# An attention phase on one core: float32 probabilities times block-diagonal values, and a transposing DMA in place of TensorE transposes

## The chip, the cores and the metric

The kernel runs on one core of a Trainium2 chip. The metric is the device time of one execution in microseconds (us). A core has TensorE (PE, matmuls and, as PEld, weight loads), VectorE (DVE), ScalarE (ACT), GpSimd (POOL) and SyncE (SP, which here only issues DMAs); each works through its own list of instructions in order, and they wait for each other through semaphores. TensorE writes to PSUM, a memory of eight banks.

## What is computed

A block with adaptive layer norm: a segmented linear-memory attention (16 heads of width 16, segments of 64 tokens) and a mixture of experts. The change lies in the attention; the part of it that matters:

```python
for each segment of 64 tokens, each of 16 heads (dk = 16):      # 8 batches x 16 segments
    A_mem  = sigma(q) @ M / (sigma(q) . z + eps)
    scores = where(causal, -inf, q @ k.T / sqrt(dk))
    A_dot  = softmax(scores) @ v
    A      = beta * A_mem + (1 - beta) * A_dot
    M, z   = update(M, z, sigma(k), v)
x = x + gate * (A.reshape(tokens, 256) @ W_o.T)
h = layernorm(x) * (1 + cb) + sb                                 # router and experts follow
```

## The kernel before

The attention runs over 64 tiles. A tile is one segment of two batches: 128 tokens, 256 features. Most matrices are float32 in the reference; the kernel multiplies in half precision by splitting an operand into a high half (the rounded value) and a low half (the rest), and adds three products (`PARTS`).

What sets the order is a table, `program`: for every engine a list of (lag, stage). In round i an engine runs each stage of its list for tile i - lag, in the order of the list. So each engine has about a dozen or more tiles in flight, and in a steady round it works once through its whole list. The lags of different engines are not on one scale (stage h1t_rest has lag 7 on VectorE and takes what t1, lag 0 on TensorE, has written). The waits of a stage are those of `k.wait(name, back)`: until the stage that counts up `name` has done the tile `back` tiles earlier. `wait_banks` waits until a PSUM bank is free. `wait_apart` does the same through a separate semaphore.

The way of a tile through the part that the change touches:

- proj_qk (L557) and proj_v (L566) project. v_high (L587, ScalarE) and v_rest (L592, VectorE) write the values to `vs` as a high and a low half, in half precision, two heads beside each other and a column of ones behind them.
- SyncE's stack_high and stack_low copy the halves of q and k into `stk` (six DMAs, L474). scores (L619) gives the scores by query, from which row_max (L626, VectorE) takes the maxima. scores_by_key (L651, L655) gives the scores by key less the maxima.
- softmax_exp (L662, ScalarE) writes the probabilities to `sc` in float32. p_high (L667, ScalarE) and p_rest (L671, GpSimd) split them into `pT`, high and low, half precision.
- pv (L751, TensorE) multiplies: 48 matmuls. The two segments of a tile lie in the two halves of the partitions, and each half of the array's rows works for one, into banks D and E. The rows of the result are the queries of two heads.
- pv_den, pv_scale and pv_dve (L758, L763, L772, VectorE) divide by the sum of the probabilities, which came out of the column of ones, and move each head to its tokens in `att_o`: four products of 64 partitions.
- a_add (L780, GpSimd) adds the memory's part. a_high (L785, ScalarE) and a_rest (L789, GpSimd) split the sum into `ah`.
- a_trans (L795, TensorE, lag 6) transposes it by four half-precision transposes into bank A, and a_act (L801, ScalarE) copies it to `aT`. w_o (L807, TensorE, lag 6) multiplies by the output weights.
- resid, res_add, stats2 and the rest up to store, router and logit_copy do the residual, the second layer norm and the router's logits.

Every third round from 33 on, ScalarE and VectorE also convert a piece of the experts' weights (L74, L76) for the phase behind. After the 64 tiles come routing and the experts; nothing there is changed. The last tiles run in rounds that hold ever fewer stages (the tail).

## Time and profile before

| | |
|---|---|
| median of 3 runs | 1298.31 us (1295.48 to 1302.30) |
| the profiled execution | 1297.96 us |
| its span | 1296.1 us |
| mean granted TensorE clock | 0.943 of full speed |
| busy: PE, PEld | 1153.3 us (89%), 979.7 us (76%) |
| busy: DVE, ACT, POOL | 907.1 us (70%), 708.2 us (55%), 932.3 us (72%) |
| attention phase, first L557 to the last router matmul | about 45 to 668 us |

The span is the time between the first and the last instruction in the trace. A share of busy time over the whole span mixes the attention with the experts' phase, in which TensorE alone is the limit; so the attention is read in stretches of its own. In the rows further down, a duration of TensorE includes the time until the result has drained, which overlaps with the next piece; the distance between two starts is what a piece costs.

### The profile page before, as it was taken

The page shows a single profiled execution, that of the slowest core. Times are in us where ns is not written, and L with a number is a line of the kernel's source. Part 1 is how long each engine was busy: PE and PEld are TensorE (multiplying, and loading weights), DVE is VectorE, ACT ScalarE, POOL GpSimd, SP SyncE. Part 2 cuts the span into 40 slices and gives each one's busy share as a digit, 9 for nine tenths or more (in the row PEclk, how much of TensorE's full clock was granted, in tenths as well). Part 3 has the DMA queues.
Part 4 walks back from the last instruction along what each step waited for, and adds up shares of the span by engine and source line. Part 5 has one row for each costly group of instructions (what it writes and reads, how often), then busy time and mean ns, then how long its engine had stood idle before and what let it go on. Part 6 is the DMA issues. An engine that isn't in the chain of part 4 may idle for free. (4 is left out here: it accounts for less than half of the span.)

```text
span 1296.1 us, 53596 instructions
## 1 busy us (share of the span) xinstructions
PE 1153.3 (89%) x19576; PEld 979.7 (76%) x19576; DVE 907.1 (70%) x2489; ACT 708.2 (55%) x1393; POOL 932.3 (72%) x989
## 2 busy tenths in 40 slices
PE   4699999999999989999723799999999999999995
PEld 1477778888777777777513688888888888888884
DVE  3699989999899999999888644444444444444442
ACT  2477888888788888888534233333333333333331
POOL 3269989999899998989831466666666666667653
PEclk8799999999899999999755899999999999999998
DMA  8323444334333333333345698999889898888870
GB/s 224 88 63 82 115 115 118 100 97 120 97 102 112 108 105 106 108 100 104 109 125 167 130 132 138 131 136 135 132 135 134 132 138 138 133 134 138 132 110 1
DMA packets 201704, 153.07 MB, mean 118 GB/s; under 512 B 101658, under 2 KB 179570, under 8 KB 201330
## 3 DMA queue, kind: packets, MB, share of 16 engines
q0 software_dynamic: 32592, 56.75, 28.8%
q1 hardware_dynamic: 160770, 81.89, 25.4%
q10 hardware_dynamic: 8096, 11.01, 3.4%
q8 instruction: 171, 2.80, 1.0%
q14 instruction: 75, 0.61, 0.2%
HBM read 63.58 MB, written 44.04 MB: 83 GB/s over the span
## 5 line engine op out<-in xcount | busy, mean ns | idle before, releaser
L1299 PE MATMUL psum<-xT,xall 128*128 128x256 f16 x3408 | 384.9, 273 | 13.7 <-DMA xT<-grow 13.7
L1299 PEld LDWEIGHTS psum<-xT,xall 128*128 x3408 | 334.1, 98 | 53.3 <-issue 14.0
L1361 POOL DMA_INDIRECT out<-late,sidx x142 | 226.8, 1597 | 165.9 <-DVE late L1350 98.8
L1307 ACT ACTIVATE sg<-psum 128x512 f32<-128x512 f32 x142 | 84.8, 597 | 280.9 <-PE psum L1299 280.9
L1312 DVE SCALAR_TENSOR_TENSOR late<-psum,sg 128x512 f32<-128x512 f32 x142 | 98.1, 691 | 184.2 <-ACT sg L1307 184.2
L1279 POOL DMA_INDIRECT grow<-moe_rows,gidx x142 | 146.3, 1030 | 85.6 <-issue 42.7
L1333 PE MATMUL psum<-w2s,hT 128*128 x1704 | 197.7, 273 | 2.8 <-DVE w2s L1387 2.6
L1333 PEld LDWEIGHTS psum<-w2s,hT 128*128 128x128 f16 x1704 | 166.6, 98 | 22.7 <-issue 3.4
L1323 DVE TENSOR_TENSOR hT<-late,hT 128x512 f16<-128x512 f32 x142 | 98.4, 693 | 98.7 <-ACT hT L1319 98.7
L1319 ACT ACTIVATE hT<-late 128x512 f16<-128x512 f32 x142 | 89.4, 630 | 111.7 <-DVE late L1312 111.0
L671 POOL TENSOR_TENSOR pT<-sc,pT 128x1024 f16<-128x1024 f32 x64 | 136.5, 2133 | 8.7 <-ACT pT L667 8.6
L557 PE MATMUL psum<-h1T,wqkv 128*128 128x128 f16 x1536 | 97.4, 220 | 0.9 <-DVE h1T L549 0.9
L557 PEld LDWEIGHTS psum<-h1T,wqkv 128*128 128x128 f16 x1536 | 91.9, 99 | 2.8 <-DVE h1T L549 1.1
L626 DVE TENSOR_REDUCE mx<-psum 128x16 f32<-128x1024 f32 x64 | 77.9, 1218 | 11.3 <-PE psum L619 10.4
L662 ACT ACTIVATE sc<-psum 128x1024 f32<-128x1024 f32 x64 | 65.6, 1025 | 22.4 <-PE psum L655 22.1
L772 DVE TENSOR_TENSOR att_o<-psum,rr 64x128 f32<-64x128 f32 x256 | 73.9, 289 | 5.0 <-DVE rr L763 0.2
L816 POOL TENSOR_TENSOR xall<-xall,gat 128x256 f32<-128x256 f32 x64 | 46.7, 730 | 39.2 <-DVE gat L813 39.2
L651 PE MATMUL psum<-stk 112*64 112x64 f16 x2048 | 59.2, 201 | 14.4 <-DVE vp L698 10.8
L667 ACT ACTIVATE pT<-sc 128x1024 f16<-128x1024 f32 x64 | 67.7, 1057 | 2.0
L651 PEld LDWEIGHTS psum<-stk 112*64 112x64 f16 x2048 | 44.5, 113 | 29.3 <-issue 17.9
L1350 DVE SCALAR_TENSOR_TENSOR late<-psum,wrow,grow 128x256 f32<-128x256 f32 x142 | 62.0, 477 | 2.2 <-PE psum L1333 2.2
L681 PE MATMUL psum<-mem,sig 64*64 64x68 f32 (+1 forms) x2048 | 59.5, 254 | 2.5 <-DVE sig L606 2.3
(263 smaller groups left out, 2298.2 us busy)
## 6 DMA issues: line engine op xcount, KB each, us to landing
stk<-qk SPq DMA_DIRECT2D x384, 64.0 KB, 2.9
moe_rows<-hrows SPq DMA_DIRECT2D x64, 256.0 KB, 4.1
out<-xall SPq DMA_DIRECT2D x64, 128.0 KB, 2.9
raw<-in_w ACTq DMA_DIRECT2D x26, 256.0 KB, 3.3
xall<-in_x ACTq DMA_DIRECT2D x16, 256.0 KB, 4.0
raw<-in_w SPq DMA_DIRECT2D x8, 512.0 KB, 9.5
xall<-in_x SPq DMA_DIRECT2D x8, 384.0 KB, 8.2
grow<-moe_rows,gidx POOLq DMA_INDIRECT x142
```

The source lines that it names most:

```text
L557: i = k.e.matmul(bkB[:, n * P:(n + 1) * P], wqkv[:, b_, c, n * P:(n + 1) * P], h1T[:, k.b, a, c, :], start=(c == 0 and (a, b_) == PARTS[0] ...
L626: done(k.e.tensor_reduce(mx[:, k.b, :], bkDE.rearrange("p h (n k) -> p (h n) k", k=SEG), axis=X, op=ALU.max, negate=True), "mx")
L651: k.e.matmul(bank[toks, gu * P + m * SEG:gu * P + (m + 1) * SEG], stk[:, k.b, h, 1, gu // 2, toks], stk[:, k.b, h, 0, gu // 2, toks], star ...
L671: done(k.e.tensor_tensor(pT[:, k.b, 1, :, :].rearrange("p n t -> p (n t)"), sc[:, k.b, :], pT[:, k.b, 0, :, :].rearrange("p n t -> p (n t) ...
L1279: k.e.indirect_dma_start(grow[:, k.j, q, :], None, rows_dram, at).then_inc(s_g[k.j], 16)
L1299: i = k.e.matmul(bank[:, n * LONG:(n + 1) * LONG], w13s[:, bass.ds(ex_reg * (G * 4 * I) + ((2 * c + b_) * 2 * I + col), P)], xT[:, k.x, a, ...
L1307: done(k.e.activation(sg[:, half, :], bGate[half][:, :], ACT.Silu, scale=1.0 / W_SCALE), "sg")
L1312: done(k.e.scalar_tensor_tensor(out=hf[:, half, :], in0=bUp[half][:, :], scalar=1.0 / W_SCALE, in1=sg[:, half, :], op0=ALU.mult, op1=ALU.m ...
L1319: done(k.e.activation(h_part(k, half, 0), hf[:, half, :], ACT.Copy), "hhi")
L1323: done(k.e.tensor_tensor(h_part(k, half, 1), hf[:, half, :], h_part(k, half, 0), ALU.subtract), "hlo")
L1333: i = k.e.matmul(bY[k.b][:, q * D:(q + 1) * D], hT[:, k.b, a, n, q * P:(q + 1) * P], w2s[:, b_, bass.ds(ex_reg * (KC * D) + n * D, D)], st ...
L1361: k.e.indirect_dma_start(out_rows, bass.IndirectOffsetOnAxis(ap=sidx[:, n:n + 1], axis=0), yo[:, k.v, q, :], None, bounds_check=B * T - 1, ...
```

## The change

Probabilities and values stay in float32. `vs` holds for each head two blocks beside each other, one for each segment of the tile: the values (and the ones) of the first segment's tokens in the first block and zeros below, the second segment's in the second block and zeros above. Multiplied by it, the probabilities of a head for both segments (128 keys on the partitions, 64 query positions) give the results of both segments beside each other. So pv makes 16 float32 matmuls on all 128 rows, 64 columns of weights and 34 columns of values each; p_high, p_rest and v_rest are gone. The result lies on 64 partitions, and the division takes two denominators of 64x16, one reciprocal of 64x32 and two products of 64x256. ScalarE writes the values in two halves (v_part). The zeros of `vs` are written once at the start by GpSimd, the ones by VectorE.

a_trans and a_act are gone too. a_turn on SyncE, behind stack_high, issues one transposing DMA from `ah` to `aT`; w_o waits for its landing and has lag 7 in place of 6, and all stages behind it have one more. Bank A now serves t1 alone.

```diff
-VW = 2 * DK + 1
+VW = DK + 1
-    vs = sb("vs", [P, 4, 2, NPAIR, VW], F16)
+    vs = sb("vs", [P, 4, H, 2, VW])
...
+        e.memset(vs[:, :, :, :, :], 0.0).then_inc(s_mem, 1)
...
+        e.tensor_scalar(inv_om[:, :], btile2[:, :], 1.0, 1.0 / A_SCALE, ALU.add, ALU.mult).then_inc(s_gb, 1)
+        e.wait_ge(s_mem, 2)
+        for b2, toks in enumerate(HALVES):
+            e.memset(vs[toks, :, :, b2, DK:VW], 1.0).then_inc(s_c, 1)
...
-        "AT": ((("h1T", -5), ("h1L", -5),),
-             (("aT", 1),)),
...
-        "T1": ((("aT", 6),),
-             (("h1T", 1), ("h1L", 1),)),
+        "T1": ((("h1T", 1), ("h1L", 1),),
+             ()),
...
+        def turned(self, back=0):
+            if self.t >= back:
+                self.e.wait_ge(s_aT[self.b], 16 * ((self.t - back) // 2 + 1))
...
-    def v_high(k):
+    def v_part(k):
         k.wait("pv")
         k.wait("PV", 4)
-        k.wait("vlo", 4)
-        done(k.e.activation(vs[:, k.j, 0, :, 0:2 * DK], bkC[:, 0:D].rearrange("p (n w) -> p n w", w=2 * DK),
-                            ACT.Copy, scale=1.0 / W_SCALE), "vhi")
-    def v_rest(k):
...
+        for b2, toks in enumerate(HALVES):
+            i = k.e.activation(vs[toks, k.j, :, b2, 0:DK], bkC[toks, 0:D].rearrange("p (h w) -> p h w", w=DK), ACT.Copy,
+                               scale=1.0 / W_SCALE)
+        done(i, "vhi")
...
-    def p_high(k):
...
-    def p_rest(k):
...
     def pv(k):
-        k.wait("plo")
-        k.wait("phi")
-        k.wait("vlo")
+        k.wait("exp")
+        k.wait("vhi")
         k.wait_banks("PV")
...
+        for c, bank in enumerate((bkD, bkE)):
+            for n in range(NPAIR):
+                h = c * NPAIR + n
+                half, u, m = n // 4, n // 2 % 2, n % 2
+                at = (half * 4 + c * 2 + u) * P + m * SEG
+                i = k.e.matmul(bank[0:SEG, n * 2 * VW:(n + 1) * 2 * VW], sc[:, k.b, at:at + SEG],
+                               vs[:, k.j, h, :, :].rearrange("p b w -> p (b w)"), start=True, stop=True, skip_group_check=True)
...
+        for b2, toks in enumerate(HALVES):
+            i = k.e.tensor_tensor(att_o[toks, k.b, :].rearrange("p (c n w) -> p c n w", c=2, w=DK), found[:, :, :, b2, 0:DK],
+                                  rr[:, k.b, :, :, b2].unsqueeze(3).to_broadcast([SEG, 2, NPAIR, DK]), ALU.mult)
...
-    def a_trans(k):
...
-    def a_act(k):
...
+    def a_turn(k):
+        k.wait_apart(("alo",))
+        k.wait_apart(("Wo", 2))
+        k.e.dma_start_transpose(aT[:, k.b, :, :, :].rearrange("p a c t -> p (a c) t"),
+                                ah[:, k.b, :, :].rearrange("p a d -> p (a d)")).then_inc(s_aT[k.b], 16)
     def w_o(k):
-        k.wait("aT")
+        k.turned()
...
-        "sync": [(4, stack_low), (3, stack_high), (13, store)],
-        "tensor": [(2, mem_mm), (11, h2_trans), (3, max_trans), (2, proj_v), (1, proj_qk), (4, pv), (6, a_trans),
-                  (3, scores_by_key), (6, w_o), (0, t1), (2, scores), (3, update), (12, router)],
+        "sync": [(4, stack_low), (3, stack_high), (7, a_turn), (14, store)],
+        "tensor": [(2, mem_mm), (12, h2_trans), (3, max_trans), (2, proj_v), (1, proj_qk), (4, pv),
+                  (3, scores_by_key), (7, w_o), (0, t1), (2, scores), (3, update), (13, router)],
```

On TensorE, in a steady round, from the projection of q and k to the output projection. Before (the names are written and read tiles; the shapes are those of the results; in brackets the waits):

```order
L557 MATMUL psum<-h1T,wqkv 128x128 x23
L751 MATMUL psum<-vs,pT 128x33 [waits a_mTh,a_mTl,a_vlo,a_mx,a_phi,a_plo]
L751 MATMUL psum<-vs,pT 128x33 x47
L795 MATMUL psum<-idh,ah 128x128 [waits a_h1T,a_h1L,a_alo,a_ahi]
L795 MATMUL psum<-idh,ah 128x128 x3
L651 MATMUL psum<-stk 64x64 [waits a_mV,a_mA,a_skt,a_mTl,s_stk2]
```

And now, at the same place (pv is L733, scores_by_key L645, w_o L779 there):

```order
L556 MATMUL psum<-h1T,wqkv 128x128 x23
L733 MATMUL psum<-vs,sc 64x34 [waits a_mTl,a_mTh,a_mx,a_vhi,a_exp]
L733 MATMUL psum<-vs,sc 64x34 x15
L645 MATMUL psum<-stk 64x64 [waits a_mV,a_mA,a_skt,a_mTl,s_stk3]
L645 MATMUL psum<-stk 64x64 x15
L649 MATMUL psum<-mTs,sel 128x128 x4
```

The 48 products have become 16, the four transposes are gone from between them and the scores, and pv waits for the exponential itself in place of the two splits.

On SyncE, in a steady round of a tile with an odd segment (only then `out` is stored). Before:

```order
L474 DMA stk<-qk 16x8x256 [waits a_qkh,a_sT]
L474 DMA stk<-qk 16x8x256
L486 DMA moe_rows<-hrows 128x512 [waits a_hlo]
L494 DMA out<-xall 64x2x256 x2
L474 DMA stk<-qk 16x4x512 [waits a_qlo]
```

And now:

```order
L473 DMA stk<-qk 16x8x256
L772 DMA_TRANSPOSE aT<-ah 128x4x128 [waits a_alo,a_Wo]
L485 DMA moe_rows<-hrows 128x512 [waits a_hlo]
L493 DMA out<-xall 64x2x256 x2
L473 DMA stk<-qk 16x4x512 [waits a_qlo]
```

The transposing DMA, with its wait for the low half of `ah` and for an earlier output projection, has come between stack_high and the stores, ahead of the next tile's stack_low.

## Rows read from the trace of the kernel before

**Rows 1.** Windows: busy time and count of PE, PEld, DVE, ACT, POOL; PEclk; DMA.
```profile
200.00:300.00 100.00, 97.20 (x2601) 81.31 (x2593) 96.43 (x311) 89.20 (x191) 95.97 (x123) 1.00 0.34 101
```

**Rows 2.** Timeline, TensorE, one round: start, length, engine, line, names, count, idle before.
```profile
250.10 1.50 PE L557 MATMUL psum<-h1T,wqkv 128*128 128x128 f16 x24
251.53 0.77 PE L751 MATMUL psum<-vs,pT 64*128 64x33 f16 x48
252.24 0.40 PE L795 MATMUL psum<-idh,ah 128*128 128x128 f16 x4
252.57 0.44 PE L651 MATMUL psum<-stk 112*64 112x64 f16 x16
...
253.88 0.82 PE L807 MATMUL psum<-wo,aT 128*128 128x256 f16 x6
254.53 0.27 PE L536 MATMUL psum<-idf,h 128*128 128x128 f32 x1
...
255.31 0.69 PE L619 MATMUL psum<-stk 112*64 112x64 f16 x32
256.23 0.47 PE L727 MATMUL psum<-vp,skt 64*64 64x68 f32 x16 [0.23 <-issue]
...
256.87 0.92 PE L681 MATMUL psum<-mem,sig 64*64 64x68 f32 x32
...
258.71 0.22 PE L557 MATMUL psum<-h1T,wqkv 128*128 128x128 f16 x1
```

**Rows 3.** Timeline, VectorE, the same round.
```profile
251.91 0.41 DVE L592 SCALAR_TENSOR_TENSOR vs<-psum,vs 128x256 f16<-128x256 f32 x1
252.24 0.41 DVE L713 SCALAR_TENSOR_TENSOR vp<-psum,vp 128x256 f32<-128x256 f32 x1
252.57 0.16 DVE L758 TENSOR_TENSOR rr<-psum,inv_om 128x16 f32<-128x16 f32 x1
...
253.05 1.19 DVE L772 TENSOR_TENSOR att_o<-psum,rr 64x128 f32<-64x128 f32 x4
```

**Rows 4.** One line, L626 on VectorE, from 87 to 629 us: durations, first and last start.
```profile
L626 DVE TENSOR_REDUCE mx<-psum x60: 1211/1215/1226, 87.1 to 628.9; 128x16 f32<-128x1024 f32 x60
```

**Rows 5.** Windows inside L681, TensorE alone: matmuls in flight.
```profile
256.91:256.96 0.05, 0.05 (x4) 1.00 0.08 10
256.97:257.00 0.03, 0.03 (x8) 1.00 0.00 0
257.03:257.06 0.03, 0.03 (x12) 1.00 0.00 0
```

**Rows 6.** Lines L727 and L619, weight loads: duration in ns, least, median, largest.
```profile
L727 PEld LDWEIGHTS psum<-vp,skt x16: 129/133/133, 256.2 to 256.4; 64*64 64x64 f32 x16
...
L619 PEld LDWEIGHTS psum<-stk x32: 106/113/113, 255.3 to 255.8; 112*64 112x64 f16 x32
```

**Rows 7.** Timeline, SyncE's DMA issues; then the landing times of line L474.
```profile
254.13 1.21 SPq L474 DMA_DIRECT2D stk<-qk  x2
...
264.07 0.52 SPq L486 DMA_DIRECT2D moe_rows<-hrows  x1
...
266.05 6.52 SPq L474 DMA_DIRECT2D stk<-qk  x6
...
DMA to landing us min/median/max: 2.6/2.8/4.3
```

**Rows 8.** Groups by line: GpSimd L671 of the page; L76 on VectorE, 87 to 629 us.
```profile
L671 POOL TENSOR_TENSOR pT<-sc,pT 128x1024 f16<-128x1024 f32 x64 | 136.5, 2133 | 8.7 <-ACT pT L667 8.6
...
L76 DVE SCALAR_TENSOR_TENSOR xall<-raw,xall x11: 1434/1477/3069, 338.3 to 622.1; 128x1024 f16<-128x1024 f32 x11
```

**Rows 9.** Timelines: GpSimd's first work after set-up; TensorE in the tail.
```profile
39.45 1.05 POOL L517 TENSOR_TENSOR rstd<-rstd,mhalf 128x4 f32<-128x4 f32 x1 [27.69 <-ACT nmr L512]
...
641.82 1.46 PE L807 MATMUL psum<-wo,aT 128*128 128x256 f16 x6 [0.69 <-ACT aT L801]
...
646.80 1.46 PE L807 MATMUL psum<-wo,aT 128*128 128x256 f16 x6 [1.05 <-ACT aT L801]
```

More of the change, by code:

```diff
@@ L265, in set_up_gpsimd @@
         e.memset(mTs[:, :, :], 0.0).then_inc(s_c, 1)
-        for b_ in range(4):
-            e.memset(vs[:, b_, 0, :, 2 * DK:VW], 1.0).then_inc(s_c, 1)
-            e.memset(vs[:, b_, 1, :, 2 * DK:VW], 0.0).then_inc(s_c, 1)
         for b_ in range(2):
@@ L349, in set_up_vector @@
         e.wait_ge(s_gb, 6)
-        pair = btile2[:, :].rearrange("p (n two) -> p two n", two=2)
-        for par in range(2):
-            rows = slice(par * SEG, (par + 1) * SEG)
-            e.tensor_scalar(inv_om[rows, :], pair[rows, par, :], 1.0, 1.0 / A_SCALE, ALU.add, ALU.mult).then_inc(s_gb, 1)
+        e.tensor_scalar(inv_om[:, :], btile2[:, :], 1.0, 1.0 / A_SCALE, ALU.add, ALU.mult).then_inc(s_gb, 1)
+        e.wait_ge(s_mem, 2)
+        for b2, toks in enumerate(HALVES):
+            e.memset(vs[toks, :, :, b2, DK:VW], 1.0).then_inc(s_c, 1)
         for j in range(1, NJ):
@@ L410, in attention @@
     s_st = [sem(f"s_st{j}") for j in range(4)]
+    s_aT = [sem(f"s_aT{b_}") for b_ in range(2)]
     PER_SEGMENT = ("eps", "pow", "nmr")
@@ L741, in pv @@
     def pv(k):
-        k.wait("plo")
-        k.wait("phi")
-        k.wait("vlo")
+        k.wait("exp")
+        k.wait("vhi")
         k.wait_banks("PV")
-        for half in range(2):
-            for gu in range(4):
-                pair = (gu // 2) * 4 + half * 2 + gu % 2
-                for a, b_ in PARTS:
-                    for r, bank in zip(HALVES, (bkD, bkE)):
-                        i = k.e.matmul(bank[:, pair * VW:(pair + 1) * VW], pT[r, k.b, a, half * 4 + gu, :],
-                                       vs[r, k.j, b_, pair, :], start=((a, b_) == PARTS[0]),
-                                       stop=((a, b_) == PARTS[-1]))
+        for c, bank in enumerate((bkD, bkE)):
[5 more added lines that the diff above has]
+                               vs[:, k.j, h, :, :].rearrange("p b w -> p (b w)"), start=True, stop=True, skip_group_check=True)
         done(i, "PV")
+    found = bkDE[0:SEG, :, 0:NPAIR * 2 * VW].rearrange("p c (n b w) -> p c n b w", b=2, w=VW)
     def pv_den(k):
@@ L757, in pv_den @@
         k.wait("ado", 2)
-        done(k.e.tensor_tensor(rr[:, k.b, :, :],
-                               bkDE[:, :, 0:NPAIR * VW].rearrange("p b (n w) -> p b n w", w=VW)[:, :, :, 2 * DK],
-                               bc_mid(inv_om[:, :], 2), ALU.mult), "pdn")
+        for c in range(2):
+            i = k.e.tensor_tensor(rr[:, k.b, c, :, :], found[:, c, :, :, DK], bc(inv_om[0:SEG, c * NPAIR:(c + 1) * NPAIR], 2),
+                                  ALU.mult)
+        done(i, "pdn")
     def pv_scale(k):
         k.wait("pdn")
-        done(k.e.reciprocal(rr[:, k.b, :, :], rr[:, k.b, :, :]), "rcp")
+        flat = rr[:, k.b, :, :, :].rearrange("p c n b -> p (c n b)")
+        done(k.e.reciprocal(flat, flat), "rcp")
     def pv_dve(k):
-        de = [bank[:, 0:NPAIR * VW].rearrange("p (n w) -> p n w", w=VW) for bank in (bkD, bkE)]
         k.wait("rcp")
@@ L768, in pv_dve @@
         k.wait("alo", 2)
-        for b2 in range(2):
-            for par in range(2):
-                r = slice(par * SEG, (par + 1) * SEG)
-                i = k.e.tensor_tensor(
-                    att_o[b2 * SEG:(b2 + 1) * SEG, k.b, :].rearrange(
-                        "p (n w) -> p n w", w=2 * DK)[:, :, par * DK:(par + 1) * DK],
-                    de[b2][r, :, par * DK:(par + 1) * DK], bc(rr[r, k.b, b2, :], DK), ALU.mult)
+        for b2, toks in enumerate(HALVES):
+            i = k.e.tensor_tensor(att_o[toks, k.b, :].rearrange("p (c n w) -> p c n w", c=2, w=DK), found[:, :, :, b2, 0:DK],
+                                  rr[:, k.b, :, :, b2].unsqueeze(3).to_broadcast([SEG, 2, NPAIR, DK]), ALU.mult)
         done(i, "ado")
@@ L782, in a_high @@
         k.wait("aadd")
-        k.wait("AT", 2)
+        k.turned(2)
         k.wait("alo", 2)
@@ L787, in a_rest @@
         k.wait("ahi")
-        k.wait("AT", 2)
+        k.turned(2)
         done(k.e.tensor_tensor(ah[:, k.b, 1, :], att_o[:, k.b, :], ah[:, k.b, 0, :], ALU.subtract), "alo")
-    def a_trans(k):
-        k.wait("ahi")
-        k.wait("alo")
-        k.wait_banks("AT")
-        for n in range(2 * G):
-            i = k.e.transpose(bkAh[:, n * P:(n + 1) * P],
-                              ah[:, k.b, :, :].rearrange("p a d -> p (a d)")[:, n * P:(n + 1) * P], idh[:, :])
-        done(i, "AT")
-    def a_act(k):
-        k.wait("AT")
-        k.wait("Wo", 2)
-        done(k.e.activation(aT[:, k.b, :, :, :].rearrange("p a c t -> p (a c t)"), bkAh[:, 0:2 * D], ACT.Copy), "aT")
+    def a_turn(k):
[3 more added lines that the diff above has]
+                                ah[:, k.b, :, :].rearrange("p a d -> p (a d)")).then_inc(s_aT[k.b], 16)
     def w_o(k):
-        k.wait("aT")
+        k.turned()
         k.wait_banks("Wo")
```

48 lines of the change are left out of this document (17 added, 31 removed).

## The prediction, made before the changed kernel was run

> **What bounds the kernel now.** I first read the windows of busy time, then one round engine by engine, then the instants at which engines wait. The attention phase is a loop of rounds in which every engine handles a different tile; it takes half of the span, and the expert phase behind it is not touched. Between 200 and 300 us TensorE is busy for 97.2% of the time, VectorE for 96.4% and GpSimd for 96.0%, ScalarE for 89.2%, at the full granted clock [rows 1]. So three engines are nearly full and the order of limits matters more than the largest share.
>
> One round between 250 and 259 us lasts 8.61 us, from one start of L557 to the next [rows 2]. TensorE waits in it once, 0.23 us in front of L727 (rows that follow closely overlap in their drain, so the work of a piece is read from start to start). Its own work is thus 8.61 - 0.23 = 8.4 us. VectorE has no idle time that the rows name in this stretch: L592, L713, L758 and L772 stand end to end [rows 3]. VectorE therefore sets the 8.61 us, and TensorE stands 0.2 us behind it. Over the 60 rounds from 87.1 to 628.9 us the mean is 541.8/59 = 9.18 us [rows 4]. Eleven of them carry a conversion of expert weights on VectorE, median 1.48 us each [rows 8]; that is 11 x 1.48/59 = 0.28 per round, and the last 0.29 are stalls on several engines.
>
> **The change, part by part.**
>
> GpSimd loses the low halves of the probabilities, L671, 2.13 us a round [rows 8]. It was near the limit and is no longer. ScalarE, at 89.2%, loses the high halves (L667) and the copy L801 and gains a second half-copy of the values, at most 0.4 for 256 elements, as L592 takes on VectorE [rows 3]. Neither can be the limit then; alone this gives no time, since VectorE was the limit.
>
> VectorE loses v_rest, 0.33 from start to start (251.91 to 252.24). Its division ran from 252.57 to 253.05 + 1.19 = 254.24, 1.7 us, in which four half-height products of 128 elements follow each other without overlap (1.19 for the four) [rows 3]. Now there are two products of 256 elements; a product of that size takes 0.41 (L713), two without overlap 0.82. In front stand two denominators and a reciprocal of twice the size; one denominator and the old reciprocal took 0.48 (252.57 to 253.05), and I take 0.63. Sum 1.45, a saving of 0.25. VectorE: 8.61 - 0.33 - 0.25 = 8.0 us a round, 9.5 with a conversion.
>
> TensorE is the crux. It loses the 48 half-precision products, 251.53 to 252.24, 0.71, and the four transposes, 252.24 to 252.57, 0.33 [rows 2]. It gains 16 float32 calls. The trace shows a float32 call as two weight loads and two matmuls (L681: 32 for 16 calls [rows 2]), so 32 pairs: a load of 64 columns, then 34 columns to multiply. What is one pair worth? L681 starts at 256.87 [rows 2]. At 256.91 to 256.96 only its first four products run, one in each quarter of the array; the second four appear only between 256.97 and 257.00, and the third by 257.03 to 257.06 [rows 5]. The first product of 68 columns does not last these 0.11 us, because the third group follows the second by 0.06; so two loads stand in the way of the second group, 0.055 each. The durations agree: a float32 load of 64 columns reads 133 ns, a half-precision load of as many 113 [rows 6]. With 0.057 a pair, the products of 34 columns hidden behind the next load, the 32 pairs take 1.83 us. They can't share the array as L681's do: all use 128 rows and the same 64 columns. Bounds: if loads hide and the products of 34 columns set the pace, half of 0.06, it is 32 x 0.031 = 1.0 us; if load and product add up, 32 x 0.088 = 2.8 us. I take 1.83, which the staggered start of L681 measures. TensorE's work becomes 8.4 - 0.71 - 0.33 + 1.83 + 0.05 for the drain of float32 into the next half-precision piece = 9.25 us.
>
> So the limit passes from VectorE (8.61) to TensorE (9.25). Rounds with a conversion were 10.1 and become 9.5 at most; as neighbouring rounds leave VectorE 1.2 us each, I let TensorE's 9.25 stand there too. For stalls I add 0.15: before they were 0.29 a round, partly waits for VectorE, which go. Ends 0 and 0.3. The mean is 9.4: 59 x 9.4 - 541.8 = +13 us.
>
> **SyncE and the transposing DMA.** a_turn stands behind stack_high and ahead of store and stack_low in the one queue. It waits for the low halves of its tile (alo), which GpSimd, now with 2 us to spare, writes a round before by its lag; I take that wait as met, and count it to the queue rival below if it isn't. What is queued behind it is store and the four DMAs of the next tile's low halves, and TensorE waits for these at L619. Before: stack_high issues at 254.13 for 1.21, store and the two out DMAs take 264.07 to 266.05, 1.98, three more issues of 0.6, then 2.8 to landing: 254.13 + 1.21 + 1.98 + 1.8 + 2.8 = 261.9 [rows 7], against L619 at 255.31 + 8.61 = 263.9. At 9.25 a round it is 264.6, so 2.6 us are free in rounds with out and 4.0 in the others. No row shows a transposing DMA. Its issue costs at least a plain one's, 0.6, and I take 1 to 2 us, upper end open; then it is hidden. Its landing has two rounds until w_o.
>
> The Trainium skill (VectorE: DVE Perf Modes, The three transpose paths) has 1309 ns for a block of 128 x 128 by DMA and 390 by TensorE; four blocks would be an estimated 5.2 us, which would still fit w_o but could hold up what is queued behind. No run here shows it.
>
> **Set-up and tail.** The larger memset of vs lies on GpSimd, which is idle for 27.69 us before its first work [rows 9]: nothing. The lag of w_o and all behind it grows by one round, so one more round of the thin tail is run; there L807 goes from 641.82 to 646.80, 5 us [rows 9]. Less what is saved in it, +4 us, between 0 and 8.
>
> **Sum.** The profiled execution took 1297.96 us, as the median 1298.31. 1298 + 13 + 4 = 1315 us.
>
> **Rivals.**
>
> Loads hide (faster). TensorE would have 8.4 us of work, VectorE 8.0, and 9.5 in 11 rounds: (48 x 8.5 + 11 x 9.5) - 541.8 = -29, +4, 1273 us. For it: six products of L807 follow each other without gaps, 253.88 to 254.53, with their loads hidden [rows 2]. Against it: those products are long; 34 columns are not, and [rows 5]. It needs a float32 load under 31 ns.
>
> Loads and products add up: no load runs beside a product of the same rows. Then it is 32 x 0.088 = 2.8 us, TensorE 10.25, with stalls 10.4 a round: 59 x 10.4 - 541.8 = +72, 1374 us. Against it L807, full height: six products of 256 columns in 0.82 us to the end of the last. The Trainium skill (TensorE: Matmul & The Clock Gate, Part 3: Packing small matmuls) states this rule, that a weight load overlaps running matmuls only where the row group differs; by it the sum is 1374, and L807 speaks against it, since six loads in front of six products would leave gaps there.
>
> The queue of SyncE becomes the limit: a_turn costs over 2.6 us, in issue, in its wait for alo, or as traffic ahead of stack_low on the same rings. The chain spans two rounds, so every microsecond above that costs half a microsecond a round. At 5 us: 1.2 in rounds with out, 0.5 in others, 0.85 x 59 = +50 on 1315, 1365 us.
>
> **How the numbers follow.** Forecast 63%, its own range 1300 to 1335 by the ends of stalls, tail and the pair (0.055 to 0.059). Loads hide 17%. Add up 7%. Queue 13%, partly near the forecast. A measurement of this kernel can tell about 0.5% from no change, 1291.8 to 1304.8. The forecast's low end reaches into that: 17% same; 20% faster; 63% slower. The range takes in the first rival and the queue's milder half: 1272 to 1350.
>
> **What would show it.** Right: starts of the new PV piece to the next one 1.8 to 1.9 us apart; rounds of 9.3 to 9.5, TensorE over 98% busy with no named wait; GpSimd about 75%, VectorE under 90%; clock at 1.0 throughout; the rounds with conversions no longer stand out. Wrong: a PV piece near 1.0 us and rounds of 8.5 (loads hide), or of 2.8 (add up); TensorE waiting for stk in front of its scores line (queue), with a DMA issue of SyncE above 2.6 us; or a tail that is over 8 us longer.

## Result: 1324.4 us, 2.1% slower

| | before | after |
|---|---|---|
| median | 1298.64 us (1295.48 to 1302.30, 4 runs) | 1324.37 us (1322.06 to 1329.66, 4 runs) |
| ratio | | 1.0206, 95% interval 1.0175 to 1.0236 |
| profiled execution, its span | 1297.96, 1296.1 us | 1329.66, 1327.9 us |
| mean granted clock | 0.943 | 0.945 |

The profiled execution of after is the longest of its four, so its parts add up to 31.8 us of difference where the medians differ by 25.7.

**The loop.** The busy time over the 59 rounds from the start of the fifth row_max to that of the last, first before, then after (columns as in [rows 1]), and behind them row_max of after (L620), which answers to [rows 4]. The columns are busy time and count of PE, PEld, DVE, ACT and POOL, then the granted clock, the busy share of the DMA engines and GB/s:

```profile
87.10:628.90 541.80, 504.83 (x13078) 419.18 (x13082) 505.63 (x1586) 456.28 (x963) 497.73 (x612) 0.98 0.38 106
```

```profile
93.00:654.60 561.60, 541.18 (x11887) 468.84 (x11888) 474.56 (x1465) 396.33 (x898) 378.92 (x548) 1.00 0.49 114
```

```profile
L620 DVE TENSOR_REDUCE mx<-psum x60: 1212/1224/1227, 93.0 to 654.6; 128x16 f32<-128x1024 f32 x60
```

The loop takes 561.6 us in place of 541.8, a mean round 9.52 in place of 9.18: +19.8 us. TensorE's busy time rises by 36.4 us, its idle time falls from 37.0 to 20.4, and the granted clock reads 1.00 in place of 0.98. VectorE loses 31, ScalarE 60 and GpSimd 119 us of work.

The rest of the 31.8 us: the first row_max starts at 59.1 in place of 55.7 us (+3.4), the fifth is 2.5 further behind it, the tail (last row_max to the first matmul of the late routing, 53.8 against 50.3) +3.5, and everything behind that, in which nothing is changed, +2.6 (616.9 us before, 619.5 after; over the fourteen traces of this case, these two and the twelve of the experiments, it lies between 616.9 and 623.0).

**One round of after.** TensorE, to set beside [rows 2] (scores is L613, update L710, the memory product L664, proj_qk L556, PV L733, scores_by_key L645 and L649, w_o L779):

```profile
481.97 0.69 PE L613 MATMUL psum<-stk 112*64 112x64 f16 x32
482.99 0.47 PE L710 MATMUL psum<-vp,skt 64*64 64x68 f32 x16 [0.33 <-issue]
...
485.47 1.50 PE L556 MATMUL psum<-h1T,wqkv 128*128 128x128 f16 x24
486.91 1.94 PE L733 MATMUL psum<-vs,sc 128*64 128x34 f32 x30
...
488.74 0.47 PE L645 MATMUL psum<-stk 112*64 112x64 f16 x14
489.15 0.40 PE L649 MATMUL psum<-mTs,sel 128*128 128x128 f16 x4
```

PV's last products mix with those of L645, so I count to L649: 489.15 - 486.91 = 2.24, less the 0.37 that L645's 16 products take by themselves (L651 before: 252.57 to 252.94), is 1.87 us for PV; the same 2.24 stands in 60 of 63 rounds. In front of L710 TensorE still waits. The undisturbed round is 9.38 us, from one start of L613 to the next (491.51 to 500.89).

VectorE from the division on (pv_den L741, reciprocal L747, products L753, q_rest L593, sigma L600), to set beside [rows 3]:

```profile
489.00 0.25 DVE L741 TENSOR_TENSOR rr<-psum,inv_om 64x16 f32<-64x16 f32 x2 [1.24 <-PE psum L733]
489.28 0.34 DVE L747 RECIPROCAL rr<-rr 64x32 f32<-64x32 f32 x1
489.66 0.85 DVE L753 TENSOR_TENSOR att_o<-psum,rr 64x256 f32<-64x256 f32 x2
490.54 0.21 DVE L806 TENSOR_SCALAR nmr<-mv,rstd 128x1 f32<-128x1 f32 x1
490.67 0.68 DVE L593 SCALAR_TENSOR_TENSOR qk<-psum,qk 128x512 f16<-128x512 f32 x1
491.27 0.68 DVE L600 SCALAR_TENSOR_TENSOR sig<-psum,ex 128x512 f32<-128x512 f32 x1
```

VectorE now idles 1.24 us until PV has ended, and then does four stages in a row of which the last, sigma, frees the bank that TensorE's update writes. The update (L710) starts 1.10 us after sigma: 492.37 after 491.27. It was so before: sigma (L606) started at 255.13, L727 at 256.23 [rows 2].

What TensorE waited for in the loop of after (us in total, times, longest):

```profile
PE psum L710 <- issue: 9.1, 46, 0.8
PE psum L613 <- DMA stk<-qk: 8.7, 10, 3.0
```

"issue" means that the profile shows nothing that TensorE waited for there; that it was sigma is shown by e3 further down. Before, the second wait stood at 0.8 us, once. It is the rival of SyncE's queue, in a small size. SyncE around the longest of these waits, and the wait, which was 2.98 us long:

```profile
188.41 5.60 SPq L473 DMA_DIRECT2D stk<-qk  x6
194.20 2.92 SPq L772 DMA_TRANSPOSE aT<-ah  x1
197.25 0.50 SPq L485 DMA_DIRECT2D moe_rows<-hrows  x1
197.80 1.33 SPq L493 DMA_DIRECT2D out<-xall  x2
199.25 5.11 SPq L473 DMA_DIRECT2D stk<-qk  x6
```

```profile
206.38 1.00 PE L613 MATMUL psum<-stk 112*64 112x64 f16 x32 [2.98 <-DMA stk<-qk]
```

The issue of the transposing DMA took 2.92 us there, and the first of the next issues for the stacks 1.79 in place of 0.6. The last of the four low-half DMAs that L613 needs was therefore issued at 202.36 only, and it landed 4.0 us later, where the median is 2.8. So late issues and a late landing share this wait. The transposing DMA over all 64, and from issue to landing:

```profile
L772 SPq DMA_TRANSPOSE aT<-ah x64: 1202/1222/2919, 84.2 to 675.4; - x64
...
DMA to landing us min/median/max: 2.4/3.3/5.7
```

### The profile page after: what moved, and what is told of

It reads as the page before. It is cut to its first block and busy times, and to the rows that moved or that the text cites. A ratio compares the mean times of both kernels' runs of the same rounds, so it can differ in the third digit from the quotient of the medians.

```text
span 1327.9 us, 50492 instructions
## 1 busy us (share of the span) xinstructions
PE 1202.0 (91%) x18296; PEld 1039.5 (78%) x18296; DVE 875.4 (66%) x2362; ACT 643.0 (48%) x1329; POOL 817.9 (62%) x918
## 5 line engine op out<-in xcount | busy, mean ns | idle before, releaser
L1251 POOL DMA_INDIRECT grow<-moe_rows,gidx x142 | 154.0, 1085 | 83.8 <-issue 42.7
L733 PE MATMUL psum<-vs,sc 128*64 128x34 f32 x2048 | 133.2, 226 | 1.4 <-DVE mTs L634 1.4
L733 PEld LDWEIGHTS psum<-vs,sc 128*64 128x64 f32 x2048 | 126.0, 139 | 8.3 <-issue 1.8
L556 PE MATMUL psum<-h1T,wqkv 128*128 128x128 f16 x1536 | 99.4, 223 | 1.0 <-DVE h1T L548 0.9
L556 PEld LDWEIGHTS psum<-h1T,wqkv 128*128 128x128 f16 x1536 | 93.8, 100 | 3.2 <-DVE h1T L548 1.1
L620 DVE TENSOR_REDUCE mx<-psum 128x16 f32<-128x1024 f32 x64 | 78.3, 1223 | 11.5 <-PE psum L613 11.2
L768 POOL TENSOR_TENSOR ah<-att_o,ah 128x256 f16<-128x256 f32 x64 | 43.0, 671 | 60.0 <-ACT ah L764 59.6
L826 POOL TENSOR_TENSOR hrows<-h,hrows 128x256 f16<-128x256 f32 x64 | 43.6, 681 | 45.7 <-ACT hrows L823 45.6
L759 POOL TENSOR_TENSOR att_o<-att_o,memA 128x256 f32<-128x256 f32 x64 | 46.6, 728 | 34.6 <-DVE att_o L753 34.6
L645 PE MATMUL psum<-stk 112*64 112x64 f16 x2048 | 66.1, 201 | 0.3 <-DVE vp L681 0.3
```

Of the source, the lines that this page charges most:

```text
L556: i = k.e.matmul(bkB[:, n * P:(n + 1) * P], wqkv[:, b_, c, n * P:(n + 1) * P], h1T[:, k.b, a, c, :], start=(c == 0 and (a, b_) == PARTS[0] ...
L620: done(k.e.tensor_reduce(mx[:, k.b, :], bkDE.rearrange("p h (n k) -> p (h n) k", k=SEG), axis=X, op=ALU.max, negate=True), "mx")
L645: k.e.matmul(bank[toks, gu * P + m * SEG:gu * P + (m + 1) * SEG], stk[:, k.b, h, 1, gu // 2, toks], stk[:, k.b, h, 0, gu // 2, toks], star ...
L733: i = k.e.matmul(bank[0:SEG, n * 2 * VW:(n + 1) * 2 * VW], sc[:, k.b, at:at + SEG], vs[:, k.j, h, :, :].rearrange("p b w -> p (b w)"), sta ...
L1251: k.e.indirect_dma_start(grow[:, k.j, q, :], None, rows_dram, at).then_inc(s_g[k.j], 16)
```

## The experiments

The means of rounds below are all taken as for the loop above, over 59 rounds. In the table, a gap is a stretch of over 0.3 us between the starts of two successive matmuls of one and the same piece of TensorE (my count from the trace, fifth to last row_max); inside a piece nothing waits for a semaphore. Each kernel was measured beside the kernel before, whose median lay between 1297.9 and 1300.6 us in these measurements; the ratios are the safer comparison.

| kernel | median us | ratio to before, 95% interval | mean round | TensorE idle in loop | gaps in pieces |
|---|---|---|---|---|---|
| before | | 1 | 9.18 | 37.0 | 15, 10.1 us |
| after | 1324.4 | 1.0206 (1.0175 to 1.0236) | 9.52 | 20.4 | 0 |
| e1 transposing DMA alone | 1312.2 | 1.0086 (1.0052 to 1.0120) | 9.26 | 60.0 | 11, 5.8 us |
| e9 the same, another place in SyncE's order | 1302.9 | 1.0023 (1.0001 to 1.0046) | 9.13 | 53.4 | 14, 9.6 us |
| e2 float32 PV alone | 1330.8 | 1.0225 (1.0181 to 1.0268) | 9.59 | 1.8 | 0 |
| e3 after, sigma early | 1318.8 | 1.0153 (1.0102 to 1.0204) | 9.33 | 11.3 | 0 |
| e5 after, a_turn elsewhere | 1318.6 | 1.0155 (1.0107 to 1.0203) | 9.35 | 12.1 | 0 |
| e12 after, both | 1306.2 | 1.0060 (1.0039 to 1.0080) | 9.18 | 2.7 | 1, 0.3 us |
| e6 after, wider products | 1337.4 (one run) | | 9.62 | | 1, 0.5 us |
| e4 PV in quarters | 1315.4 | 1.0101 (1.0067 to 1.0135) | 9.36 | 45.5 | 11, 6.4 us |
| e7 quarters, sigma early, a_turn elsewhere | 1302.9 | 1.0036 (1.0009 to 1.0062) | 9.13 | 31.8 | 25, 19.6 us |
| e8 e7 and conversions on GpSimd | 1307.0 | 1.0071 (1.0044 to 1.0098) | 9.23 | 39.3 | 24, 20.5 us |
| e10 quarters, sigma early, TensorE transposes | 1299.3 | 0.9991 (0.9966 to 1.0016) | 9.05 | 17.1 | 16, 13.7 us |
| e11 e10 and conversions on GpSimd | 1302.5 | 1.0021 (1.0001 to 1.0040) | 9.05 | 16.9 | 12, 9.2 us |

### The two parts apart

e1 is the kernel before with a_turn in place of a_trans and a_act, as in the change, and one round more of lag for w_o and what stands behind it. The two lists of SyncE and TensorE:

```diff
-        "sync": [(4, stack_low), (3, stack_high), (13, store)],
-        "tensor": [(2, mem_mm), (11, h2_trans), (3, max_trans), (2, proj_v), (1, proj_qk), (4, pv), (6, a_trans),
-                  (3, scores_by_key), (6, w_o), (0, t1), (2, scores), (3, update), (12, router)],
+        "sync": [(4, stack_low), (3, stack_high), (7, a_turn), (14, store)],
+        "tensor": [(2, mem_mm), (12, h2_trans), (3, max_trans), (2, proj_v), (1, proj_qk), (4, pv),
+                  (3, scores_by_key), (7, w_o), (0, t1), (2, scores), (3, update), (13, router)],
```

> The kernel before, with only the transposing DMA (and its lag) in place of a_trans and a_act; probabilities and values in half precision as before. Theory (VectorE's 8.61 us of work sets the round before; TensorE loses 0.33 that it had to spare, the DMA is hidden): steady rounds stay at 8.61, the tail is 4 us longer: 1302 us, 1296 to 1306. Rival (the transposing DMA holds SyncE's queue and so the stacks): TensorE waits for stk in front of the scores, rounds over 8.8, over 1308 us.

It was 1312.2 us, as the rival had it. The scores are L621 and the update L729 there:

```profile
PE psum L729 <- issue: 24.2, 41, 1.0
PE psum L621 <- DMA stk<-qk: 17.1, 15, 2.0
```

TensorE waits 17.1 us for stk, where the kernel before waited 0.8. The mean round rose from 9.18 to 9.26 only, 4.6 us in the loop, the tail is 2.5 us longer and what lies behind it, unchanged, 4.5. The first row_max started at 59.1 in place of 55.7 us, though e1's set-up is that of the kernel before. In all fourteen traces it lies between 55.7 and 59.8 us, with the kernel before at the early end; e1 and e9, with its set-up, read 59.1 and 58.8. So some 3 us of each difference to its profiled execution may be chance; there is only one trace of the kernel before.

e2 has the float32 PV and the transposes on TensorE:

```diff
-        "sync": [(4, stack_low), (3, stack_high), (7, a_turn), (14, store)],
-        "tensor": [(2, mem_mm), (12, h2_trans), (3, max_trans), (2, proj_v), (1, proj_qk), (4, pv),
-                  (3, scores_by_key), (7, w_o), (0, t1), (2, scores), (3, update), (13, router)],
...
+        "sync": [(4, stack_low), (3, stack_high), (13, store)],
+        "tensor": [(2, mem_mm), (11, h2_trans), (3, max_trans), (2, proj_v), (1, proj_qk), (4, pv), (6, a_trans),
+                  (3, scores_by_key), (6, w_o), (0, t1), (2, scores), (3, update), (12, router)],
```

> The changed kernel with a_trans on TensorE and a_act back in place of the transposing DMA; the float32 PV stays. Theory A (a chain sets the changed kernel's rounds of 9.38 us: update, the PV piece, VectorE's division, q_rest and sigma, update again; TensorE has 0.22 us to spare behind PV): the transposes use up this 0.22, a round is 9.49, 59 x 0.11 = +6, the tail 3.5 shorter: 1327 us, no wait before the update line. Theory B (TensorE's own work alone sets the round): 0.33 x 59 = +19, less 3.5: 1340 us.

1330.8 us, between the two. Its undisturbed rounds are 9.60 us, and TensorE is idle for 1.7 us of the whole loop. One window, and one round:

```profile
400.00:500.00 100.00, 99.97 (x2160) 86.29 (x2159) 85.51 (x266) 78.97 (x176) 69.39 (x100) 1.00 0.38 106
```

```profile
509.68 2.05 PE L731 MATMUL psum<-vs,sc 128*64 128x34 f32 x32
511.67 0.40 PE L772 MATMUL psum<-idh,ah 128*128 128x128 f16 x4
```

Theory A had the transposes use up the wait of 0.22 us in front of the update and leave a round of 9.49. The wait is gone, but the transposes cost their full 0.33 on top of TensorE's 9.16; and PV with a full-height piece behind it takes 1.99 (509.68 to 511.67), 0.12 more than with L645's behind it, whose products mixed with PV's last. 9.16 + 0.33 + 0.12 = 9.61. Before the update no wait is left, and a round is now TensorE's own work, each like the other. So the float32 PV is the larger part of the loss. The transposing DMA takes 0.33 + 0.12 = 0.45 us a round off TensorE's work; after got 0.22 of it (9.60 to 9.38), the wait for sigma took the rest, and the waits for the stacks most of what was left (mean rounds of 9.59 and 9.52).

### The wait for sigma and the place of a_turn

e3 changes VectorE's order (q_rest goes ahead of the division, ln2_shift behind sigma, so that sigma follows the division at once), e5 SyncE's, e12 both:

```diff
-        "vector": [(2, aggr), (9, mem_a), (9, mem_v), (0, stats), (9, v_new), (11, pv_den),
-                  (11, pv_scale), (11, pv_dve), (15, ln2_shift), (8, q_rest), (8, sigma), (14, resid),
+        "vector": [(2, aggr), (9, mem_a), (9, mem_v), (0, stats), (9, v_new), (8, q_rest), (11, pv_den),
+                  (11, pv_scale), (11, pv_dve), (8, sigma), (15, ln2_shift), (14, resid),
```

```diff
-        "sync": [(4, stack_low), (3, stack_high), (7, a_turn), (14, store)],
+        "sync": [(4, stack_low), (8, a_turn), (3, stack_high), (14, store)],
```

> The changed kernel with another order on VectorE: q_rest ahead of the PV division, where VectorE idles 1.24 us, and ln2_shift behind sigma. Nothing else is changed. Theory A (the chain through division and sigma releases the update 1.10 us after sigma's start, and costs 0.22 us a round): the wait before the update line goes, the round is 9.16, 59 x 0.22 = -13: 1311 us. Theory B (the wait is for something else, or another takes its place): 1324 us, steady rounds stay at 9.38.

> The changed kernel with a_turn at another place of SyncE's order: behind stack_low and ahead of stack_high, one round later by its lag (8), where SyncE waits anyway for the scores by key (96.6 us in 52 waits). Theory (the 1.22 us of a_turn's issue stands between stack_high and stack_low and makes the stacks late in rounds with out): TensorE's waits for stk in front of the scores line, 8.7 us between 93 and 640 us, fall under 2 us, and with what they drag behind the loop gets 6 to 9 us shorter: 1316 us; steady rounds stay at 9.38. Rival (not its place but its many small packets delay the stacks' transfers): the waits stay near 9 us, 1324 us.

> The changed kernel, with its float32 PV of 32 pairs, and both repairs of order: q_rest and sigma early on VectorE, a_turn between stack_low and stack_high on SyncE. Theory (the two causes are separate and there is no third one in the loop: no gaps inside TensorE's pieces at this number of instructions): rounds of 9.15 us without outliers, 59 x 9.2 = 543 in the loop, as much as the 541.8 of the kernel before; with set-up and tail 4 to 8 us longer 1303 to 1308 us. Rival (the two gains overlap, or a new wait comes up): 1312 us or more.

In e3 the update follows the scores without a wait, 0.63 us after their start, and the round is 9.15 us:

```profile
459.47 0.69 PE L613 MATMUL psum<-stk 112*64 112x64 f16 x32
460.10 0.47 PE L710 MATMUL psum<-vp,skt 64*64 64x68 f32 x16
```

In e5 no wait for stk is named in the whole loop, and the rounds stay at 9.38. Both theories hold in the traces. The medians, 1318.8 and 1318.6, are 5.6 and 5.8 below after's, where 13 and 8 were expected; e3's four runs reach from 1312.9 to 1327.8, and it still has its waits for stk. e12 removes both. Its windows, to set beside [rows 1], and its row_max:

```profile
200.00:300.00 100.00, 99.97 (x2212) 87.11 (x2213) 85.82 (x274) 73.78 (x169) 69.00 (x103) 1.00 0.44 116
400.00:500.00 100.00, 99.88 (x2229) 87.09 (x2226) 89.58 (x278) 75.98 (x174) 73.85 (x105) 1.00 0.50 129
```

```profile
L620 DVE TENSOR_REDUCE mx<-psum x59: 1215/1225/1226, 88.7 to 620.2; 128x16 f32<-128x1024 f32 x59
```

The loop's 59 rounds take 561.6 us in after, 551.4 in e5, 550.5 in e3 and 541.3 in e12: -10.2, -11.1, and together -20.3. So in the traces the two causes are separate and add up: 0.17 us a round for a_turn's place, 0.19 for sigma. TensorE is idle for 2.7 us of e12's loop: nothing else is left. The medians bear this out less exactly (-5.6 for e3, -5.8 for e5, -18.1 for e12), with intervals of 6 to 7 us either way for e3 and e5; and the one trace of after is of its slowest execution, that of e3 of its fastest. e12 took 1306.2 us, as expected. It is 1.4% below after and 0.6% above before: its rounds are as long as the mean of before's. What remains in the profiled executions, 8.2 us, is the start (1.6), the tail (3.2) and what lies behind it (3.9), less 0.5 in the loop.

> The kernel before with the transposing DMA as its only change, as in the earlier run of that kind (1312 us), but a_turn stands between stack_low and stack_high in SyncE's order. Theory (its place in the queue made the stacks late: 17.1 us of waits for stk): the waits fall under 4 us, the kernel comes within 4 us of the one before, 1298 to 1305. Rival (its packets cost on the rings wherever it stands): 1308 us and more.

e9, the kernel before with the DMA at the better place (the same edit of SyncE's order as e5's), bears it out from the other side: waits for stk are 6.4 us in place of 17.1 (under 4 were expected), and 1302.9 us are 9.3 below e1. TensorE has less work there than before and the time does not fall; its wait in front of the update rose from 14.2 to 26.2 us instead, which fits the reading that VectorE and its order of stages set those rounds.

### What a pair costs

```diff
-                i = k.e.matmul(bank[0:SEG, n * 2 * VW:(n + 1) * 2 * VW], sc[:, k.b, at:at + SEG],
-                               vs[:, k.j, h, :, :].rearrange("p b w -> p (b w)"), start=True, stop=True, skip_group_check=True)
+                at_o = n * 2 * VW
+                i = k.e.matmul(bank[0:SEG, at_o:at_o + 4 * VW], sc[:, k.b, at:at + SEG],
+                               bc_mid(vs[:, k.j, h, :, :].rearrange("p b w -> p (b w)"), 2), start=True, stop=True, skip_group_check=True)
```

> The changed kernel with each PV product reading its 34 columns of values twice, 68 columns per pair; the second half is written beside the first and overwritten by the next product. Same number and size of weight loads. Theory (loads set the pace, 0.057 a pair, the product of 34 columns lies behind the next load): PV grows from 1.87 us to at most 2.2, for 68 columns about equal a load. Rival (load and product add up, or columns count in full): 32 x 0.031 = +1.0, PV 2.9 us, steady rounds of 10.4.

Twice the columns, the same loads:

```profile
483.32 2.00 PE L734 MATMUL psum<-vs,sc 128*64 128x68 f32 x30
...
485.63 0.40 PE L649 MATMUL psum<-mTs,sel 128*128 128x128 f16 x4
```

485.63 - 483.32 - 0.37 = 1.94 us, 0.07 more than with 34 columns, where the rival had 1.0, and the undisturbed round goes from 9.38 to 9.45. So the products are hidden by the loads, at 68 columns almost entirely. Loads of 64 columns in float32 set the pace, 1.87/32 = 0.058 us each, and neither the columns nor their sum with the load do.

The Trainium skill (TensorE: Matmul & The Clock Gate, LDWEIGHTS (loading the stationary operand)) says that a load takes its number of columns over 1.2, in ns, 53 for 64 columns. The 58 ns here are near that; an estimate by it would have been 32 x 53 = 1.7 us for PV. The Trainium skill (the same page, Part 3: Packing small matmuls) has the rule that a load overlaps matmuls only in another row group. After and e6 speak against it, since doubling the columns in the same 128 rows cost 0.07 us.

### PV in quarters, and the search for a faster kernel

Half of what after's PV multiplies is zeros. e4 takes one segment and one head a product, 64 rows and 64 columns, in the four quarters of the array in turn:

```diff
-                i = k.e.matmul(bank[0:SEG, n * 2 * VW:(n + 1) * 2 * VW], sc[:, k.b, at:at + SEG],
-                               vs[:, k.j, h, :, :].rearrange("p b w -> p (b w)"), start=True, stop=True, skip_group_check=True)
...
+                for m, lanes in enumerate(HALVES):
...
+                    for r, bank in zip(HALVES, (bkD, bkE)):
+                        i = k.e.matmul(bank[lanes, pair * VW:(pair + 1) * VW], sc[r, k.b, at:at + SEG],
+                                       vs[r, k.j, 2 * pair + m, :], start=True, stop=True)
```

> The changed kernel with float32 PV split into 32 products of 64 keys x 64 queries x 17 columns, one segment and head each, which take turns in the four quarters of the array; no zeros are multiplied, the result has the layout of the kernel before, and its four-part division. 64 load-matmul pairs in place of 32. Theory (float32 loads of 64 columns set the pace at 0.055 each, and those of different quarters run beside each other, as for the memory product): PV takes 64 x 0.055 / 4 = 0.9 to 1.0 us, TensorE's work is 8.3, VectorE's 8.28, steady rounds 8.4 to 8.6: 1324 - 59 x 0.75 = 1280 us. Rival 1 (a pair can't start faster than every 25 ns): PV 1.6, rounds 8.9 to 9.1: 1300 us. Rival 2 (loads pass one at a time whatever their quarter): PV 3.5 us, rounds 11: over 1400 us.

PV fell to 1.05 us for 64 pairs, 0.016 each, so loads of different quarters do run beside each other (L733 to L644, 534.63 to 535.68). But the commonest round is 8.79, not 8.5, since the update now starts 1.08 us after the scores, whose work is 0.63. The median round is 9.23, the mean 9.36, and the kernel took 1315.4 us where 1280 was expected:

```profile
534.63 1.12 PE L733 MATMUL psum<-vs,sc 64*64 64x17 f32 x64
535.68 0.44 PE L644 MATMUL psum<-stk 112*64 112x64 f16 x16
...
538.42 0.69 PE L612 MATMUL psum<-stk 112*64 112x64 f16 x32
539.50 0.47 PE L709 MATMUL psum<-vp,skt 64*64 64x68 f32 x16 [0.38 <-issue]
```

e7 adds both repairs of order, e8 moves the experts' conversions to GpSimd, e10 is e7 with the transposes back on TensorE and no transposing DMA, e11 is e10 with e8's edit (e7's edits are those of e4, e3 and e5 put together, e10's those of e4 and e3 on the kernel with the transposes; this is e8's core, with raw_low called on GpSimd behind res_add, where VectorE called it in choice_c, and ScalarE scaling the piece beforehand):

```diff
-            w13_low(e, w13s, raw[:, n % NRAW, :], n).then_inc(s_rlo, 1)
+            e.tensor_tensor(w13_part(w13s, n, 1), raw[:, n % NRAW, :], w13_part(w13s, n, 0), ALU.subtract).then_inc(s_rlo, 1)
...
+                  res_add: lambda e, i: raw_low(e, i - 2)}
```

> PV in quarters (as in the earlier run with 32 products of 64 x 64 x 17), a_turn between stack_low and stack_high, and q_rest and sigma early on VectorE. Theory (three separate causes: 0.82 us of TensorE's work, the chain through sigma, SyncE's queue): TensorE's work is 8.35, VectorE's 8.3; steady rounds 8.4 to 8.5, no wait before the update line, stk waits under 2 us; rounds with a conversion about 9.7; mean 8.7: 1324 - 59 x 0.82 = 1276 us. Rival (VectorE, at 8.3 and with its conversions, becomes the limit and its order makes new waits): rounds of 8.8 and more, 1290 us or over.

> The kernel with all three edits, and the low halves of the experts' conversions on GpSimd (ScalarE scales the piece first, GpSimd subtracts), where they took VectorE 1.3 to 1.5 us every third round from round 41 on. Theory (VectorE has nothing to spare, GpSimd has 25%): rounds with conversions no longer stand out, mean 8.5: 10 us less than without, 1266 us. Rival (a piece takes GpSimd over 2 us in one stretch and holds its rows, or ScalarE's extra 1 us is in the way): no gain, 1276 us or more.

> PV in quarters and q_rest and sigma early on VectorE, but a_trans on TensorE and a_act as in the kernel before; no transposing DMA. TensorE's work is 8.35 + 0.33 = 8.68 us, VectorE's 8.28 and 9.7 in rounds with a conversion. Theory A (the gaps inside TensorE's pieces come from its instructions being loaded late behind other traffic, and fewer DMA packets leave fewer of them; the tail is one round shorter): mean rounds 8.9 to 9.0, 1285 to 1292 us, faster than the kernel before. Theory B (TensorE issues as many instructions as in the run with all three edits, and their number alone makes the gaps): 24 or more gaps inside pieces, mean rounds 9.2 and more, 1300 us or over.

> The previous kernel (PV in quarters, transposes on TensorE, q_rest and sigma early) with the low halves of the experts' conversions on GpSimd and their scaling on ScalarE. In that kernel's trace every third round from the 42nd on lasts about 9.04 us instead of 8.67. Theory (VectorE's conversion of 1.3 to 1.5 us makes these rounds long, and both engines that take it have room): these rounds fall to 8.7, 11 x 0.36 = 4 us less: 1295 us, ratio 0.996. Rival (as with the transposing DMA, where the same edit gave nothing: what limits is the gaps inside TensorE's pieces): 1299 us or more.

e7 missed its 1276 us by 27. Some of its rounds are 8.4 to 8.6 as expected, but the mean is 9.13. TensorE's work of 8.35 leaves idle time, and a good part of it lies where nothing waits for anything, in the middle of pieces. One such gap in e7, inside PV, and one in the kernel before, inside scores_by_key (L651):

```profile
102.81 0.80 PE L733 MATMUL psum<-vs,sc 64*64 64x17 f32 x40
104.18 0.53 PE L733 MATMUL psum<-vs,sc 64*64 64x17 f32 x20 [0.58 <-issue]
```

```profile
101.60 0.41 PE L651 MATMUL psum<-stk 112*64 112x64 f16 x14
102.69 0.22 PE L651 MATMUL psum<-stk 112*64 112x64 f16 x2 [0.69 <-issue]
```

Whether a kernel has such gaps goes with how fast TensorE uses up its instructions (matmuls a round over the mean round). The six kernels at 20.9 to 22.0 matmuls per us have none or one; the eight at 23.5 to 26.3 have 11 to 25. Within the eight the rate doesn't order them: e11 and e10 are the fastest, at 26.3, with 12 and 16, e4 at 24.9 has 11, e7 and e8 at 25.6 and 25.3 have 25 and 24. The six are also the kernels with the float32 PV of 32 pairs, so the rate is not the only thing in which they differ.

The traces have DMA transfers of instructions, 16 KB each (queue q8). Over the loop of e7 and over that of after:

```profile
q8 instruction: 113, 1.85, 1.6%
```

```profile
q8 instruction: 97, 1.59, 1.3%
```

That is one for every 242 to 246 matmuls and weight loads in each of the fourteen kernels, so they are TensorE's; in e7 one every 4.8 us. And the gaps go with them, by the times of the transfers in the traces. In all fourteen kernels together there are 130 gaps, and every one ends 1.2 to 1.9 us after the end of such a transfer, where chance would give some 20. The gap shown of e7 ends at 104.18, the transfer at 102.90; that of before at 102.69 and 101.11. So in these gaps TensorE very probably had run out of instructions and went on with those just loaded. Why a transfer comes too late at one time and not at another is not shown; no run took this cause away alone. e10 has more matmuls than e7 but less other traffic beside them (the DMA engines' busy share is 0.40 in its loop, 0.51 in e7's), and fewer gaps, which is Theory A in direction; e4, with a share of 0.51 and 11 gaps, does not fit it. e10 came out at 1299.3 us (12 runs, 1287.7 to 1301.8) where 1285 to 1292 was expected. It is level with the kernel before, and no version that beats it was found. e8 and e11 show that VectorE's conversions were not what held these kernels: moving them changed nothing or cost a little (1307.0 and 1302.5 us, where 1266 and 1295 were expected). Why e8 lies 4 us above e7, and e11 3 above e10, is open.

## Why the prediction was right, step by step

The forecast, 1315 us with a range of its own from 1300 to 1335, and its sign held: 1324.4. By its own steps:

- **PV on TensorE, +1.83 and 0.05 for the drain: right.** 1.87 measured. That float32 loads of 64 columns set the pace, as the staggered start of L681 said, is shown by e6. Both rivals built on this price are out: the bounds 1.0 and 2.8 were far from what came.
- **TensorE's work 9.25: nearly.** e3 and e12 show it without waits, 9.15. The 0.1 comes from the work before: from L619 to L727 I took 0.92 - 0.23 = 0.69, and e3 shows that the scores take 0.63. So TensorE idled 0.29 us there, and its work before was 8.32, not 8.4.
- **"The limit passes from VectorE to TensorE": right only in part.** VectorE's work fell from 505.63/59 = 8.57 to 474.56/59 = 8.04 us a round, 0.53 for the 0.58 forecast, and it idled 1.24 us while PV ran, and TensorE still waited for it, 0.22 us in the undisturbed rounds (update 0.86 behind the scores, 0.63 of it work), because sigma stood behind the division, which waits for PV. I had seen this wait in the kernel before, 0.23 in front of L727, and put it down to VectorE being full. It was a chain through both engines: a longer PV pushes it along as it is. VectorE's own busy time before was 8.2 us a round without the conversions, not 8.61.
- **Stalls, 0.15 a round, ends 0 and 0.3: mis-sized.** 9.52 - 9.18 (e12) = 0.34, above the upper end: 0.19 for the wait for sigma and 0.17 for the stacks. That the mean round was only 0.12 over the forecast's 9.4 is partly luck: TensorE's work had been taken 0.10 too high, which hid nearly half of the stalls that were missing. The loop gave 6.8 us more than forecast, of the 9.4 by which 1315 was too low. In the profiled pair the start came 5.9 us later and the unchanged part behind the tail took 2.6 more, neither in my sum; both vary from kernel to kernel by more than that, so I can't say how much of them is the change.
- **The clock and the stalls of before.** Not in my sum: before's 541.8 us contain 10.1 us of gaps in pieces, and five stretches with a granted clock at half, 24 us in all; after's loop has one, of 3.4 us, and no gap. Before's windows read 0.95 between 300 and 400 us and 0.98 between 400 and 500, and in after both read 1.00. That the gaps and the half clock are nearly gone is part of why TensorE's work rose by 49 us (59 x 0.83) and the loop by only 19.8. The prediction let half of before's stalls go for another reason (waits for VectorE), so its 9.4 came near by a way that is right only in part.
- **"It is hidden" (a_turn on SyncE): wrong, by a small amount.** Its issue cost 1.22 us in the median, inside my 1 to 2, and the wait for alo, which I took as met, was: SyncE has no named wait for ah in after's loop. The 2.6 us of free time in rounds with out were counted with a median landing. In such a round of after stack_low starts at 495.81, its fourth issue 1.8 later, lands 2.8 behind that, at 500.4, and L613 starts at 500.89: 0.5 us to spare (this one landed in 2.4, so 0.8). An issue of 2.92 or a landing of 5.9 us, which both occur, goes past that. So the rival of the queue, at 13%, came in part: 8.7 us of waits. e5 moved the issue and kept the packets, and the waits went. That leaves the place in the order as the cause, by late issues and perhaps by late landings too: of the stacks' 386 DMAs, 61 took over 4 us to land in after and 24 in e5.
- **VectorE's division, 1.45: nearly.** 489.00 to 490.54 is 1.54.
- **GpSimd about 75%: wrong.** It is 65 to 70%. 0.96 x 8.61 - 2.13 is 6.1 us, 65% of a round of 9.4; the prediction's 75% has no such division by the longer round.
- **"TensorE over 98% busy with no named wait": wrong for after,** 95.4% between 200 and 300 us, with the waits shown above, and right for e12, 99.97%. That rounds with conversions no longer stand out holds: the eleven take 9.49 us in the mean and the others 9.53; before it was 10.25 and 8.93. "Clock at 1.0 throughout" fails in the loop for the 3.4 us at 206.5 alone.
- **Tail +4: right,** 3.5. **Set-up 0:** the memset cost nothing that can be told from the 55.7 to 59.8 us over which the first row_max is spread.

## What to carry to other kernels

When an engine is nearly full and another waits for it, look in the order of its stages for the one that the other waits for before calling the engine the limit: two stages moved, with no work saved, were worth 0.19 us a round here, and a DMA issue put where its queue waits anyway 0.17. For float32 matmuls of few columns count the weight loads, not the columns, and avoid zeros by using the quarters of the array (PV 1.05 us in place of 1.87). Free time of a queue has to be set against its late landings, not the median.

## What the runs showed of the hardware

- A float32 load of 64 columns in 128 rows with its product costs 0.058 us with 34 columns to multiply (after) and 0.061 with 68 (e6); in the four quarters in turn 0.016 us per pair (e4).
- The float32 PV costs 0.12 us more in front of the full-height half-precision transposes (e2, 1.99) than in front of small products, which start between its last ones (after, 1.87).
- A transposing DMA of 128 x 512 in half precision, SBUF to SBUF: 1.22 us to issue (up to 2.92), 3.3 us from issue to landing (2.4 to 5.7). The prediction's estimate from the Trainium skill (VectorE: DVE Perf Modes, The three transpose paths), 5.2 us for four blocks one after the other, is too high for the median.
- In after, TensorE waited from 203.40 to 206.38; the granted clock then read 0.50 from 206.5 to 209.9, which is the lower level, 1.2 GHz, and 1.00 again from 210 to 217 us. In before, TensorE waited 2.14 us up to 342.31, and the stretch from 341.7 to 351.9 read 0.50.
- TensorE can stop in the middle of a piece without a semaphore, up to 2.7 us from one matmul to the next (e8). All 130 such gaps of over 0.3 us end 1.2 to 1.9 us after a 16 KB transfer of its instructions has ended; the kernels with them use 23.5 matmuls per us and more, those at 22.0 and less have none or one.
